# Low-rank factors of gate/up and the first layer: T before the rows, split rows for the natural sum, one weight piece in split passes

**Trace summary.** One profiled execution on the slowest core, in us unless ns is written; L12 is line 12 of the kernel. 1 busy time (PEld: TensorE's weight loads), 2 busy tenths in 40 slices (PEclk: granted clock), 3 DMA queues, 4 the chain that ended last, 5 costly groups with the idle time before them and its releaser, 6 DMA issues.

```text
span 56.1 us, 804 instructions; the slowest of 8 cores (55.0 to 56.1 us)
## 1 busy us (share of the span) xinstructions
PE 49.8 (89%) x296; PEld 39.1 (70%) x296; DVE 30.8 (55%) x52; ACT 28.7 (51%) x54; POOL 15.4 (27%) x20
## 2 busy tenths in 40 slices
PE   1999980799999999999999999999899999999810
PEld 1995730341483878866999999789679797899700
DVE  3011054002495889985979985885639627476400
ACT  1800440000619597376778727669679378931220
POOL 4006800000000058118988700000792920000000
PEclk9999999999999999999999999999999999999999
DMA  0598999999999999999999999997100000000022
GB/s 0 137 355 154 258 254 301 319 308 305 383 330 355 326 309 319 319 316 316 313 320 307 314 297 320 367 327 283 67 9 0 0 12 0 6 0 0 0 93 94
DMA packets 3799, 11.91 MB, mean 212 GB/s; under 512 B 674, under 2 KB 946, under 8 KB 3796
## 3 DMA queue, kind: packets, MB, share of 16 engines
q1 hardware_dynamic: 3332, 11.15, 62.3%
q0 software_dynamic: 320, 0.71, 4.9%
q10 hardware_dynamic: 144, 0.01, 0.2%
HBM read 11.60 MB, written 0.26 MB: 212 GB/s over the span
## 4 chain that ended last, share of the span: by engine, by line
DMA 48%; PE 33%; ACT 6%; SPq 4%; issue 2%; DVE 2%
PE banks L566 31%; DMA w_raw<-l_w 28%; DMA w_raw<-gu 20%; ACT w_hl L336 3%; SPq L277 3%; PE banks L671 2%; DVE w_hl L452 2%; ACT act_nat L358 1%; ACT l_b_rows L336 1%; SPq L282 1%; ACT out_nat L336 1%; ACT x_nat L336 0%
## 5 line engine op out<-in xcount | busy, mean ns | idle before, releaser
L452 DVE TENSOR_TENSOR w_hl<-w_raw,w_hl 128x512 fp32r<-128x512 f32 (+2 forms) x18 | 17.2, 981 | 5.1 <-ACT w_hl L336 4.8
L336 ACT ACTIVATE w_hl<-w_raw 128x512 fp32r<-128x512 f32 (+2 forms) x18 | 14.6, 832 | 2.1 <-DMA w_raw<-down_pairs 1.5
L566 PE MATMUL banks<-w_raw 128*128 128x512 f32 (+1 forms) x28 | 12.9, 589 | 2.1 <-DMA w_raw<-gu 2.0
L566 PE MATMUL banks<-w_hl,x_hl 128*128 128x256 f32 (+2 forms) x78 | 14.6, 322 | 0.0
L566 PEld LDWEIGHTS banks<-w_hl,x_hl 128*128 128x128 f32 x78 | 11.5, 189 | 1.2 <-ACT w_hl L336 0.5
L566 PEld LDWEIGHTS banks<-w_raw 128*128 128x128 f32 x28 | 5.2, 199 | 6.3 <-DMA w_raw<-gu 3.4
L566 PE MATMUL banks<-w_hl,act_hl 128*128 128x256 f32 x60 | 8.3, 289 | 0.0
L566 PEld LDWEIGHTS banks<-w_hl,act_hl 128*128 128x128 f32 x60 | 7.6, 190 | 0.4 <-issue 0.2
L566 PE MATMUL banks<-warm 128*128 128x256 f32 x27 | 6.5, 391 | 1.2 <-DVE warm L497 1.2
L566 PEld LDWEIGHTS banks<-warm 128*128 128x128 f32 x27 | 5.1, 266 | 2.3 <-DVE warm L497 1.2
L336 ACT ACTIVATE gu_b_rows<-gu_b_raw 32x512 fp32r<-32x512 f32 (+1 forms) x3 | 1.6, 573 | 6.2 <-DMA gu_b_raw<-gu_b,index 6.2
(11 more groups left out here) (71 smaller groups left out, 54.8 us busy)
## 6 DMA issues: line engine op xcount, KB each, us to landing
w_raw<-gu SPq DMA_DIRECT2D x7, 512.0 KB, 12.5
w_raw<-down_pairs SPq DMA_DIRECT2D x5, 512.0 KB, 15.4
w_raw<-l_w SPq DMA_DIRECT2D x4, 512.0 KB, 13.8
w_raw<-gu SPq DMA_DIRECT2D x2, 704.0 KB, 16.1
w_raw<-piece SPq DMA_DIRECT2D x1, 448.0 KB, 5.2
w_raw<-piece SPq DMA_DIRECT2D x1, 320.0 KB, 3.1
out<-out_nat SPq DMA_DIRECT2D x2, 128.0 KB, 1.8
w_raw<-down_tail SPq DMA_DIRECT2D x1, 192.0 KB
```

The lines of the kernel that those rows point to most:

```text
L336: return nc.scalar.activation(dst, src, ACT.Copy)
L452: return nc.vector.tensor_tensor(dst, src, hi.bitcast(F32), ALU.subtract)
L566: return nc.tensor.matmul(dst, stationary, moving, start=start, stop=True, skip_group_check=True)
```

**Timings so far.**

| | before |
|---|---|
| measured, median of 3 runs | 58.21 us (58.18 to 58.72) |
| the profiled execution | 58.22 us, span 56.1 us on the slowest core (55.0 to 56.1) |
| TensorE matmul busy | 49.8 us (89%) |
| VectorE, ScalarE, GpSimd busy | 30.8, 28.7, 15.4 us |
| granted TensorE clock | full in every slice |
| DMA busy share | full from about 4 us to 38 us, some 300 GB/s |
| chain of waits, by engine | DMA 48%, PE 33%, ACT 6% |
| ScalarE rounding of a piece, 128 x 1024 | 1.05 us |
| VectorE subtraction of a piece, 128 x 1024 | 1.22 us |

**Computes.**

```python
# layer 0
gate = x @ W_gate.T + 0.5 * (x @ A_gate.T) @ B_gate.T      # 512 -> 1376, rank 16
up   = x @ W_up.T   + 0.5 * (x @ A_up.T)   @ B_up.T
act  = silu(gate) * up
x = x + act @ W_down.T + 0.5 * (act @ A_down.T) @ B_down.T # 1376 -> 512
# layer 1: low-rank alone, rank 16
x = x + (x @ B1.T) @ A1.T
# layer 2: rank 32
x = x + x @ W2.T + 0.5 * (x @ A2) @ B2.T
# layer 3: rank 16, with a bias
x = x + x @ W3.T + bias + (x @ A3.T) @ B3.T
```

**Change tried.**

1. Piece 4 is no longer exact: ScalarE rounds it, VectorE subtracts, and TensorE makes three split passes, behind the gate/up low-rank product, which moves ahead of the piece.
2. On ScalarE, T of gate and up is copied ahead of the rounding of the first two chunks of rows; on VectorE the copies of rows come first, then T's low parts, then the rows' low parts.
3. The first layer's natural sum is made from split rows and a split T of 96 partitions, for both halves at one place, instead of exactly with one half behind the transposed sum and one in the second layer. ScalarE rounds the rows and makes one more copy of T, VectorE makes three copies of the first factor and the low parts, GpSimd copies the high rows once. The transposed sum stays exact.
4. The low parts of the rows of layers 2 and 3 move from GpSimd to VectorE.

```diff
@@ -46,12 +46,12 @@
-EXACT = C0 + [5, 9]
+EXACT = [0, 1, 2, 3, 5, 9]
 OVER = {11: 2, 12: 3, 13: 4, 14: 5, 15: 6, 16: 7, 17: 8, 18: 9, 19: 10}
...
-SPLIT = [n for n in C1 if n not in EXACT] + [n for n in C2 if n not in EXACT] + DOWN + W2 + W3
+SPLIT = [4] + [n for n in C1 if n not in EXACT] + [n for n in C2 if n not in EXACT] + DOWN + W2 + W3
 SPLIT_AT = {n: sum(PIECE_COLS[m] for m in SPLIT[:i]) for i, n in enumerate(SPLIT) if n not in W2 + W3}
@@ -146,13 +147,15 @@
         l1_b_raw = sb("l1_b_raw", [BLOCK, HID])
+        l1_b_rows = sb("l1_b_rows", [ROWS, HID], F32R)
         l2_b_raw = sb("l2_b_raw", [BLOCK, HID])
...
         t_gu = [sb(f"t_{n}", [ROWS, SEQ], F32R) for n in ("gate", "up")]
-        t_l1 = sb("t_l1", [BLOCK, SEQ])
+        t_l1_raw = sb("t_l1_raw", [BLOCK, SEQ])
+        t_l1 = sb("t_l1", [ROWS, SEQ], F32R)
         t_l2 = sb("t_l2", [P, SEQ], F32R)
@@ -250,14 +254,14 @@
-        COPIED_N = {"gu": 1}
+        COPIED_N = {"gu": 1, "l1": 2}
         COLS_N = {"down": 1, "l2": 2, "l3": 3}
-        B_N = {"gu0": 1, "gu1": 2, "gu2": 3, "l2": 4, "l3": 5}
+        B_N = {"gu0": 1, "gu1": 2, "gu2": 3, "l2": 4, "l1": 5, "l3": 6}
         B_COPIED_N = {"gu0": 1, "gu1": 2, "gu2": 3}
-        L_ROWS_N = {"l2": 3, "l3": 5}
+        L_ROWS_N = {"l2": 2, "l1": 3, "l3": 4}
         LOW_N = {"gu": 1, "down": 2, "l1": 3, "l2": 4, "l3": 5}
         T_HI_N = {"gate": 1, "up": 2, "l1": 3, "l2": 5, "l3": 7}
-        T_N = {"gate": 1, "up": 2, "l2": 3, "l3": 4}
+        T_N = {"gate": 1, "up": 2, "l1": 3, "l2": 4, "l3": 5}
         X_N = {"x": 1, "x1": (2, 3), "x2": (4, 5)}
@@ -319,16 +323,15 @@
-            def l_rows(name, rows, raw, copies):
-                high = rows[0:BLOCK, :].bitcast(F32)
+            def l_rows(name, rows, copies):
                 pool.wait_ge(b_hi, B_N[name])
                 for block in range(1, copies + 1):
-                    nc.gpsimd.tensor_copy(rows[block * BLOCK:(block + 1) * BLOCK, :], high).then_inc(l_rows_ready, 1)
-                nc.gpsimd.tensor_tensor(rows[(copies + 1) * BLOCK:(copies + 2) * BLOCK, :], raw, high,
-                                        ALU.subtract).then_inc(l_rows_ready, 1)
-
-            l_rows("l2", l2_b_rows, l2_b_raw[:, :], 2)
-            l_rows("l3", l3_b_rows, l3_b_raw[0:BLOCK, :], 1)
+                    nc.gpsimd.tensor_copy(rows[block * BLOCK:(block + 1) * BLOCK, :],
+                                          rows[0:BLOCK, :].bitcast(F32)).then_inc(l_rows_copied, 1)
+
+            l_rows("l2", l2_b_rows, 2)
+            l_rows("l1", l1_b_rows, 1)
+            l_rows("l3", l3_b_rows, 1)
@@ -378,13 +381,14 @@
             copy(l3_b_rows[ROWS:L3_ROWS, :], l3_b_raw[ROWS:L3_ROWS, :]).then_inc(bias_hi, 1)
-            for c in range(2):
-                gu_b_hi(c)
+            unit_hi(4, None)
             act.wait_ge(low_done, LOW_N["gu"])
...
                                      scale=gu_scale[w]).then_inc(t_hi, 1)
+            for c in range(2):
+                gu_b_hi(c)
             unit_hi(6, None)
@@ -412,13 +416,15 @@
             b_hi_rows(l2_b_landed, l2_b_rows[0:BLOCK, :], l2_b_raw[:, :])
+            b_hi_rows(gathered["l1_b"], l1_b_rows[0:BLOCK, :], l1_b_raw[:, :])
             x_copy("down", 0)
...
             act.wait_ge(low_done, LOW_N["l1"])
-            copy(t_l1[:, :], low("l1", slice(0, BLOCK))).then_inc(t_hi, 1)
+            copy(t_l1_raw[:, :], low("l1", slice(0, BLOCK))).then_inc(t_l1_copied, 1)
+            copy(t_l1[:, :], low("l1", slice(0, ROWS))).then_inc(t_hi, 1)
             unit_hi(17, 1)
@@ -465,13 +471,18 @@
-            def gu_b_rest(c):
-                raw = gu_b_chunk(gu_b_raw, slice(0, BLOCK), c)
+            def gu_b_copy(c):
                 dve.wait_ge(gathered["gu_b"], 16)
-                nc.vector.tensor_copy(gu_b_chunk(gu_b_rows, slice(BLOCK, 2 * BLOCK), c), raw).then_inc(b_copied, 1)
-                dve.wait_ge(b_hi, B_N[f"gu{c}"])
-                lo(gu_b_chunk(gu_b_rows, slice(2 * BLOCK, ROWS), c), raw,
-                   gu_b_chunk(gu_b_rows, slice(0, BLOCK), c)).then_inc(b_ready, 1)
+                nc.vector.tensor_copy(gu_b_chunk(gu_b_rows, slice(BLOCK, 2 * BLOCK), c),
+                                      gu_b_chunk(gu_b_raw, slice(0, BLOCK), c)).then_inc(b_copied, 1)
+
+            def b_lo_rows(name, dst, raw, hi):
+                dve.wait_ge(b_hi, B_N[name])
+                lo(dst, raw, hi).then_inc(b_ready, 1)
+
+            def gu_b_lo(c):
+                b_lo_rows(f"gu{c}", gu_b_chunk(gu_b_rows, slice(2 * BLOCK, ROWS), c),
+                          gu_b_chunk(gu_b_raw, slice(0, BLOCK), c), gu_b_chunk(gu_b_rows, slice(0, BLOCK), c))
@@ -509,20 +520,24 @@
             a_copies("gu_a", gu_a_cols, gu_a_raw[:, :])
+            unit_lo(4, None)
             mid = slice(BLOCK, 2 * BLOCK)
             for c in range(2):
-                gu_b_rest(c)
+                gu_b_copy(c)
             dve.wait_ge(t_hi, T_HI_N["up"])
...
                     scalar=gu_scale[w][mid, :], op0=ALU.mult, op1=ALU.subtract).then_inc(t_ready, 1)
+            for c in range(2):
+                gu_b_lo(c)
             unit_lo(6, None)
...
             act_lo_part(0, CHUNK_TILES[0])
-            gu_b_rest(2)
+            gu_b_copy(2)
+            gu_b_lo(2)
             product(1)
@@ -533,16 +548,22 @@
             unit_lo(14, None)
+            a_copies("l1_a", l1_a_cols, l1_a_raw[:, :])
             unit_lo(15, 0)
...
             unit_lo(16, 1)
+            b_lo_rows("l2", l2_b_rows[ROWS:P, :], l2_b_raw[:, :], l2_b_rows[0:BLOCK, :])
             x_copy("down")
+            b_lo_rows("l1", l1_b_rows[2 * BLOCK:ROWS, :], l1_b_raw[:, :], l1_b_rows[0:BLOCK, :])
             unit_lo(17, 0)
+            dve.wait_ge(t_hi, T_HI_N["l1"])
+            lo(t_l1[mid, :], low("l1", mid), t_l1[mid, :]).then_inc(t_ready, 1)
             unit_lo(17, 1)
...
                 x_lo_half(X_N["x1"][h], X1_T[h], 2 * h)
+            b_lo_rows("l3", l3_b_rows[2 * BLOCK:ROWS, :], l3_b_raw[0:BLOCK, :], l3_b_rows[0:BLOCK, :])
             dve.wait_ge(t_hi, T_HI_N["l2"] - 1)
@@ -596,9 +617,9 @@
             def gu_split(n, w_part):
-                c = 1 if n in C1 else 2
+                c = 0 if n in C0 else 1 if n in C1 else 2
                 width = CHUNK_W[c]
-                tiles = [C1.index(n)] if c == 1 else [2 * C2.index(n), 2 * C2.index(n) + 1]
+                tiles = {0: [n - 1], 1: [n - C1[0]], 2: [2 * (n - C2[0]), 2 * (n - C2[0]) + 1]}[c]
                 if w_part:
@@ -683,14 +704,15 @@
             gu_exact(3)
-            gu_exact(4)
             pe.wait_ge(cols_copied, COPIED_N["gu"])
...
             last.then_inc(low_done, 1)
+            pe.wait_ge(x_lo, X_N["x"])
+            gu_split(4, 0)
+            gu_split(4, 1)
             gu_exact(5)
             gate_up_lora(0)
-            pe.wait_ge(x_lo, X_N["x"])
             gu_split(6, 0)
@@ -728,8 +750,7 @@
             def l1_low(k):
-                return mm(low("l1", slice(0, BLOCK)), l1_a_raw[:, k * BLOCK:(k + 1) * BLOCK], x0_raw[:, tile(k)],
-                          start=(k == 0))
+                return mm(low("l1", slice(0, ROWS)), three_blocks(l1_a_cols, k), x0_raw[:, tile(k)], start=(k == 0))
@@ -737,7 +758,7 @@
             keep_warm(1)
-            pe.wait_ge(gathered["l1_a"], 16)
+            pe.wait_ge(cols_copied, COPIED_N["l1"])
             pe.wait_ge(x0_ready, 1)
@@ -746,12 +767,16 @@
             pe.wait_ge(gathered["l1_b"], 16)
-            pe.wait_ge(t_hi, T_HI_N["l1"])
+            pe.wait_ge(t_l1_copied, 1)
             for h in range(2):
                 for i in range(2):
-                    last = mm(banks[:, X1_T[h], tile(i)], l1_b_raw[:, tile(2 * h + i)], t_l1[:, :])
+                    last = mm(banks[:, X1_T[h], tile(i)], l1_b_raw[:, tile(2 * h + i)], t_l1_raw[:, :])
                 last.then_inc(x1_transposed, 1)
-            resid_mm(0, t_l1[:, :], l1_b_raw[:, :])
+            pe.wait_ge(l_rows_copied, L_ROWS_N["l1"])
+            pe.wait_ge(b_ready, B_N["l1"])
+            pe.wait_ge(t_ready, T_N["l1"])
+            for h in BOTH:
+                resid_mm(h, t_l1[:, :], l1_b_rows[:, :])
@@ -785,9 +810,9 @@
                 l2_square(j, 1, 0, 0)
-            resid_mm(1, t_l1[:, :], l1_b_raw[:, :])
             l2_square(0, 0, 0, 1)
-            pe.wait_ge(l_rows_ready, L_ROWS_N["l2"])
+            pe.wait_ge(l_rows_copied, L_ROWS_N["l2"])
+            pe.wait_ge(b_ready, B_N["l2"])
             pe.wait_ge(t_hi, T_HI_N["l2"])
@@ -818,7 +843,8 @@
             pe.wait_ge(bias_ready, 1)
-            pe.wait_ge(l_rows_ready, L_ROWS_N["l3"])
+            pe.wait_ge(l_rows_copied, L_ROWS_N["l3"])
+            pe.wait_ge(b_ready, B_N["l3"])
             pe.wait_ge(t_hi, T_HI_N["l3"])
```

More of the change, by code:

```diff
@@ L139, in lora_chain_program @@
         gu_a_cols = sb("gu_a_cols", [P, KT, 3, BLOCK])
+        l1_a_cols = sb("l1_a_cols", [P, KT, 3, BLOCK])
         down_a_cols = sb("down_a_cols", [P, FT - 1, 2 * RANK], F32R)
@@ L229, in lora_chain_program @@
```

(3 more changed lines are left out.)

**Estimate beforehand.** The chain of waits runs through the second-layer weights' transfer, landing at 37.8. The second layer starts about 0.5 us later, 0.63 saved puts TensorE 0.15 ahead, but ScalarE, about 0.2 late, holds it: +0.2, 58.4 us, range 57.8 to 59.0.

**Outcome.** The edit saved 1.0% of the run time.

The change made the kernel a little faster: ratio of the times after to before 0.9895, 95% interval 0.9863 to 0.9927, so about 0.61 us of 58.2, or 57.6 us. The forecast was 58.4 us with a range of 57.8 to 59.0, most likely no change within 1%; faster by over 1% had been given a chance of 0.17.

The account below looks back on a forecast made before the run.

Parts of the forecast that it names:

- the gate/up stage on a core where piece 4 lands last: Gate/up stage: low-rank product fills TensorE's wait, but piece 4's third pass awaits conversions; piece 5 still near 16.7, about nothing won.
- the first layer begins 0.55 us later, the second layer's first product 0.5: First layer's entry: added rounding (0.52) and row subtraction (0.68) ahead of the x copies delay both layers by these amounts.
- The forecast's own way to a faster end: Copies of x had unseen slack, so only the 0.9 us saved on TensorE counts; about 57.5 us.
- TensorE ends only 0.15 us ahead, and ScalarE eats that: After the second layer: TensorE gains 0.15 net, but ScalarE, about 0.2 late with third-layer weights and x copy, holds its transposes.
- the exact sum's share in the second layer: Second half's exact natural sum leaves the second layer: 0.69 us busy, about 0.63 on TensorE's path.
- the first layer's shorter half: First half's natural sum in the first layer shrinks from 0.59 to about 0.2 us.
- the lone price of 0.68: VectorE's row subtraction ahead of its copy of x, charged at 0.68 us.

**Why the prediction was wrong, point by point.**

**The outcome and its main cause.** The kernel became 1.05% faster (0.73% to 1.37%), about 57.6 us, where 58.4 (+0.2 us, range 57.8 to 59.0) was forecast. The main cause is the first layer's natural sum, made from split rows. Made exactly from float32 numbers it stood as 0.69 us of matmul in the middle of the second layer, and as 0.59 us in the first; made from split rows both halves together take about 0.5. With the edits to the first layer and the rows alone, and the gate/up stage as before, the ratio was 0.983 (0.977 to 0.989), and the stretch from the second layer's first product to the transpose of its output took 3.48 us instead of 3.95 on all eight cores. With only the rows' low parts moved from GpSimd to VectorE, the sum still exact, the stretch stayed at 3.94 and the ratio was 1.001 (0.994 to 1.008). With the gate/up edits alone it was 0.996 (0.991 to 1.002), so nothing of that part is shown to pay.

**A term that the forecast did not have.** About 0.25 of the 0.61 us lies outside the cores' spans: the measured time less the slowest core's span was 1.91 to 2.20 us in 47 executions of the kernel before and 1.78 to 1.87 in the 22 of the kernel after. It fell to 1.87 on average when only the rows' low parts moved off GpSimd, which at the same time made the slowest core's span 0.34 longer. So this part goes with that move and not with the natural sum; by what way stays open. Within the spans about 0.36 us are left (an estimate, 0.61 less 0.25), and the stages below have to account for that much.

**Step that held: the gate/up stage on a core where piece 4 lands last.** The forecast had piece 5 start at 16.7 and nothing won. It started at 16.73. The third split pass waits for 1.06 us of ScalarE and 1.23 of VectorE behind the landing, which takes up what the shorter passes and the earlier low-rank product give. Piece 6, one piece further, comes 0.25 us later on such cores (landing + 5.13 instead of + 4.88), a small cost that the forecast didn't have. With piece 4 left exact behind the same product, piece 6 came 3.9 us behind piece 4's start on four cores and 4.1 to 4.5 on the others.

**Step that was missed: cores whose gathered rows come late.** On four of eight cores of the kernel before, TensorE waited not for piece 4 but for T's low part, which stood on VectorE behind the conversion of the rows. On core 0 the timeline of before has the rows' copy waiting for the gather, and TensorE waiting 1.03 us for T behind it:

```profile
15.50 0.42 DVE L471 CAST gu_b_rows<-gu_b_raw 32x512 fp32r<-32x512 f32 x1 [2.35 <-DMA gu_b_raw<-gu_b,index]
...
18.31 0.33 DVE L517 SCALAR_TENSOR_TENSOR t_up<-banks,index_parts_sb,t_up 32x128 fp32r<-32x128 f32 x1
...
18.70 0.51 PE L566 MATMUL banks<-gu_b_rows,t_gate 96*128 96x512 f32 x1 [1.03 <-DVE t_up L517]
```

There the new order is worth nearly 1 us (3.77 to 2.8 behind the rows' start). The forecast, read from one core, had no such term. How much of it reaches the time stays open: the gate/up edits alone gave no resolved difference, and they help some cores and cost others 0.25, while the slowest can be of either kind.

**Step that failed: the first layer begins 0.55 us later, the second layer's first product 0.5.** The entry of the first layer is where ScalarE and VectorE copy the two halves of x out of PSUM and TensorE transposes them. The forecast took the slowest core's chain, in which ScalarE, just done with late weights, sets the copy of x, and charged the added rounding (0.52) and subtraction (0.68) ahead of the two copies as 0.55 for every core. On that core (core 1) the two transposes of x did move apart, from 0.39 to 0.97 us. Yet from the down tail's exact product to the second layer's first product it took 6.94 us instead of 6.84, so 0.10 more and not 0.5: the first transpose came 0.22 sooner behind the down tail, the second layer's weights having landed 0.9 us earlier in that execution (luck, as far as the runs show), and the way from the second transpose was 0.26 shorter. And core 1 was the exception. On the other seven cores of the kernel before one of the two copies of x, or both, waited for TensorE: ScalarE's by up to 1.22 us, VectorE's by up to 1.41. Core 4, in ScalarE's timeline:

```profile
37.41 0.61 ACT L336 ACTIVATE l_b_rows<-l_b_raw 32x512 fp32r<-32x512 f32 x1
39.25 0.38 ACT L336 ACTIVATE x_nat<-banks 128x256 f32<-128x256 f32 x1 [1.22 <-PE banks L566]
```

After the change the two transposes of x are 0.52 us apart on the two cores where TensorE is late, as before, and 0.70 to 0.97 on the six others. Beside core 1's 0.58 the cost is thus 0 to 0.45 us, and it is smallest on the cores that are late for TensorE's sake. The mechanism is real: in a variant of the change whose moved subtractions put the transposes 1.35 apart (median), the time was 0.9 us longer than with the whole change. But it is not one cost of 0.55 for all cores. The forecast's own way to a faster end, slack ahead of the copies of x that it didn't see, was near what happened; it gave 57.5 us and no chance of its own.

**Step of the wrong size: TensorE ends only 0.15 us ahead, and ScalarE eats that.** The forecast put the exact sum's share in the second layer at 0.63, and let the first layer's shorter half count for next to nothing. From the low-rank product to the second layer's rows the difference is 0.82 (2.42 to 1.60 us). ScalarE did hold the next transpose, by 0.22 us, as forecast; what passed was 0.46. Another 0.17 came from the way between the second transpose and the second layer's first product, and 0.04 was lost behind: 0.59 us against an entry cost of 0 to 0.45. From the down tail to the output copy that leaves 0.21 in the median (16.22 to 16.01), and 0.31 on core 1 (16.40 to 16.09). The forecast charged 0.5 for the entry and let only 0.3 of the savings pass, and so got +0.2 where within the spans about -0.36 was measured.

**What stays open.** The way by which the time outside the spans fell by 0.25 us is not known. The edits to the first layer and the rows alone (0.983) came out below the whole change (0.9895), with intervals that overlap a little, each against other executions of the kernel before. With piece 4 left exact and everything else changed the ratio was 0.984 (0.978 to 0.991). Whether the gate/up edits, the split of piece 4 above all, cost something in the whole is therefore not settled. With the additions at the entry moved behind the copies of x, the entry was free on every core and the second layer 0.27 us longer, at the same ratio (0.988, 0.982 to 0.994): VectorE's low part of x then came too late. So the net price of the additions at the entry was not measured alone.

**What to carry to other kernels.**

When a time is set by the slowest of several cores, read the disputed wait on all of them: whether the engine that gets new work was waiting there for the one that gets relief decides how much of the new work costs time, and the slowest core of one execution can be the exception. In this kernel an exact float32 product between split ones, in a stretch where TensorE is the last to come, was worth splitting although VectorE's busy time rose from 30.8 to 33.0 us with the edits that go with it, since on most cores much of the new work lay in front of a wait for TensorE. Work moved off such an entry in a full queue came back at a later operation of that queue, here as 0.27 us. And when the stages of all cores don't add up to the measured difference, compare the measured time less the slowest core's span: here it held 0.25 us of the 0.61.

**What the hardware showed.**

GpSimd's copies and VectorE's subtractions of two SBUF inputs lengthened each other. A subtraction of 32x512 took 0.68 us alone and 0.98 beside a copy; a copy of 32x512 took 0.60 to 0.62 alone and 0.96 as the mean of three beside subtractions. Core 2 after the change, GpSimd and VectorE:

```profile
38.34 2.88 POOL L329 CAST l_b_rows<-l_b_rows 32x512 fp32r<-32x512 f32 x3 [6.64 <-ACT l_b_rows L339]
43.24 0.61 POOL L329 CAST l_b_rows<-l_b_rows 32x512 fp32r<-32x512 f32 x1 [2.02 <-ACT l_b_rows L339]
...
38.60 0.98 DVE L458 TENSOR_TENSOR l_b_rows<-l_b_raw,l_b_rows 32x512 fp32r<-32x512 f32 x1
39.61 0.42 DVE L506 COPY x_nat<-banks 128x256 f32<-128x256 f32 x1
```

VectorE's copy of x out of PSUM took 0.42 us beside them, as always. The Trainium skill, "SBUF — State Buffer", section "SBUF: two separate sides", says that an operation of VectorE with two SBUF inputs and one of GpSimd that reads SBUF take turns on one shared pair of ports, each holding it for the whole instruction. The traces agree: the subtractions and the copies suffer, the copy out of PSUM does not, and the subtraction's extra 0.30 us is less than one copy of 0.60, as a wait for one already running would give. The forecast had taken the lone price of 0.68 for a place where GpSimd starts copying at the same signal.
